# Node statistics taken in the first sums, six node tiles loaded ahead, and flags loaded in pieces, in a graph network kernel

### Which function is being tuned?

```python
def reference(x, src, dst, edge_attr, ...):
    h = maximum(layernorm(x), 0)
    agg = segment_sum(h[dst], src, N)            # first sums
    x = x + (relu((agg + h) @ W1 + b1) @ W2 + b2)   # node network
    h = maximum(layernorm(x), 0)
    y = h
    for l in range(5):
        a = leaky(y @ W1[l] + b1[l]) @ W2[l] + b2[l]
        e = leaky(edge_attr @ We1[l] + be1[l]) @ We2[l] + be2[l]
        agg = segment_sum(a[src] * e * dot_scale[l], dst, N)
        y = layernorm(y + agg * res_w[l]) * ln_g[l] + ln_b[l]
    return x + y
```

### What does the change do?

The statistics of all 98 node tiles are taken in the first sums: four tiles are loaded beside each body, into columns of `flags` that are not used yet, VectorE's `bn_stats` runs over them in two halves per body, and means and reciprocal roots of all nodes are made once at the end. The node network reads them, so its own statistics leave it; it has eight buffers and loads six tiles ahead, and loads a piece of `flags` in every fourth tile. Gathers run four bodies ahead rather than two, into four buffers, which also lie in `flags`. The two clearing stores ahead of the node network go to ScalarE's queue without waits between. In the layers one product and one sum over 512 columns replace eight operations of 64 columns, the sum one step later, and the gathers wait for the clearing of their own buffer.

```diff
-CREDIT = 4
+CREDIT = 8
...
+        def node_tiles(b, h):
+            for q in range(h * PER // 2, (h + 1) * PER // 2):
+                if not isinstance(b.i, int) or b.i * PER + q < BLK:
+                    tail = isinstance(b.i, int) and b.i * PER + q == FULL
+                    yield q, b.i * PER + q, TAIL if tail else P
...
+            def load_rows(b):
+                for h in (0, 1):
+                    sp.wait_ge(s[f"seen{h}"], b.prev)
+                    for q, tile, n in node_tiles(b, h):
+                        sp.dma_start(XS[0:n, q], x[bass.ds(tile * BN, n * NB), :].rearrange("(p g) f -> p g f", g=NB)).then_inc(xs_in[q], 16)
...
-            staged(sp, BODIES, (1, load), (0, store_e))
+            staged(sp, BODIES, (1, load), (0, load_rows), (0, store_e))
             sp.wait_ge(flags_out, 16)
             sp.wait_ge(agg_zeroed, 16 * CLEARS)
-            fv = flag_d.rearrange("(o a b c) -> o a b c", o=1, a=2, c=GRP)
-            for a in (0, 1):
-                sp.dma_start(flags[a * F:(a + 1) * F, :].rearrange("p (b c) -> p b c", c=GRP),
-                             fv[:, a, :, :].to_broadcast([F, BODIES, GRP])).then_inc(flags_in, 16)
...
-            steps = [(3, next_idx), (2, ready), (0, ready_to_add)]
+            steps = [(4, ready), (0, ready_to_add)]
             for k in range(0, ET, 2):
-                steps += [(0, add_one(k)), (0, add_one(k + 1)), (2, gather_one(k)), (2, gather_one(k + 1)), (0, landed(k)), (0, landed(k + 1))]
-            staged(pool, BODIES, *steps, (0, all_added))
+                steps += [(0, add_one(k)), (0, add_one(k + 1)), (4, gather_one(k)), (4, gather_one(k + 1)), (0, landed(k)), (0, landed(k + 1))]
+            staged(pool, BODIES, *steps, (0, all_added), (5, next_idx))
...
+            def node_stats(h):
+                def step(b):
+                    for q, tile, n in node_tiles(b, h):
+                        dve.wait_ge(xs_in[q], b.value("xs_in", (b.i + 1) * 16))
+                        at = tile * NB
+                        for g in range(NB):
+                            nc.vector.bn_stats(xst[0:n, bass.ds(at + g, 1), :].rearrange("p o c -> p (o c)"), XS[0:n, q, g, :])
+                    dve.drain()
+                    dve.sem_inc(s[f"seen{h}"], 1)
+                return step
+
+            def front_add(b):
                 dve.wait_ge(s["rels"], b.now)
                 dve.wait_ge(s["added"], b.older)
...
-            staged(dve, BODIES, (1, front), (0, find(0)), (0, find(1)), (0, find(2)), (1, passed_tiles))
+            staged(dve, BODIES, (1, front), (0, node_stats(0)), (1, front_add), (0, find(0)), (0, find(1)), (0, node_stats(1)), (0, find(2)), (1, passed_tiles))
...
+            nc.vector.tensor_tensor(means[:], xst[:, :, 1], xst[:, :, 4], ALU.add)
...
+            nc.vector.scalar_tensor_tensor(xdf[:], xm2[:], 1.0 / F, xdf[:], ALU.mult, ALU.add).then_inc(ns_var, 1)
...
-        X = sb("fm_X", [P, 4, NB, F])
-        A = sb("fm_A", [P, 4, NB, F])
+        X = sb("fm_X", [P, 8, NB, F])
+        A = sb("fm_A", [P, 8, NB, F])
...
+            def load_flags(b):
+                if b.c % 4:
+                    return
+                body = b.j * (b.turn // 4) + b.c // 4
+                of = flag_d.rearrange("(o a b c) -> o a b c", o=1, a=2, c=GRP)
+                for a in (0, 1):
+                    sp.dma_start(flags[a * F:(a + 1) * F, bass.ds(body * GRP, GRP)],
+                                 of[:, a, bass.ds(body, 1), :].rearrange("o b c -> o (b c)").to_broadcast([F, GRP])).then_inc(flags_in, 16)
...
-            staged(sp, BLK, (3, load), (0, store))
+            staged(sp, BLK, (6, load), (1, load_flags), (0, store), turn=8)
...
-                norm_stats(nc, dve, t, s, b, X[:, b.w], 0, NB, n).then_inc(s["stats"], 1)
-                norm_moments(nc, dve, t, s, b, NB, n)
-                nc.vector.scalar_tensor_tensor(t["ctr"][0:n], over(t["tw"][0:n], F), -0.5, X[0:n, b.w], ALU.mult, ALU.add).then_inc(s["centred"], 1)
+                mean = means[0:n, bass.ds(b.i * NB, NB)]
+                nc.vector.scalar_tensor_tensor(ctr[0:n], over(mean, F), -0.5, X[0:n, b.x], ALU.mult, ALU.add).then_inc(s["centred"], 1)
...
-            staged(act, BLK, (1, turned), (0, out_turned), (2, rstd), (1, back))
+            act.wait_ge(yclear, 1)
+            for u in (0, 1):
+                act.dma_start(x1_d[u * BN:(u + 1) * BN, :].rearrange("(p g) f -> p g f", g=NB), Y[:, u]).then_inc(y_out[u], 16)
+            staged(act, BLK, (1, turned), (0, out_turned), (1, back), turn=8)
...
-                for g in range(NB):
-                    last = nc.vector.scalar_tensor_tensor(ON[0:CP, b.u, g, :], NODE0[0:CP, g * F:(g + 1) * F], AL[:, b.u, g:g + 1],
-                                                          XN[:, b.w, g, :], ALU.mult, ALU.add)
-                last.then_inc(sn["out"], 1)
+                nc.vector.tensor_tensor(ON[0:CP, b.u], NODE0[0:CP, :].rearrange("p (g f) -> p g f", g=NB), over(AL[:, b.u, :], F),
+                                        ALU.mult).then_inc(sn["out"], 1)
+
+            def n_add(b):
+                dve.wait_ge(sn["out"], b.now)
+                nc.vector.tensor_tensor(ON[0:CP, b.u], ON[0:CP, b.u], XN[:, b.w], ALU.add).then_inc(sn["row"], 1)
...
-                        [(0, n_out), (1, stats_src), (1, stats_dst), (1, n_v(2)), (1, norm(S2)), (2, n_red(0)),
+                        [(0, n_out), (1, stats_src), (0, n_add), (1, stats_dst), (1, n_v(2)), (1, norm(S2)), (2, n_red(0)),
```

More of the change, by code:

```diff
@@ L38 @@
 CC = CHAIN // 2
+BN = P * NB
+BLK = FULL + 1
+PER = -(-BLK // BODIES)
 W1_C, W2_C, E1_C, E2_C, SH_C, ES_C, G_C, B_C, BIAS_C = 0, 128, 192, 320, 448, 576, 704, 768, 832
@@ L53, with __init__ @@
 SROW = L + 1
-CREDIT = 4
+CREDIT = 8
 class Body:
-    def __init__(self, eng, c, j, count, layer):
-        self.eng, self.i, self.u, self.w, self.known = eng, j * 4 + c, c % 2, c % 4, {}
-        self.c, self.j, self.count, self.layer = c, j, count, layer
+    def __init__(self, eng, c, j, count, layer, turn):
+        self.eng, self.i, self.u, self.w, self.x, self.known = eng, j * turn + c, c % 2, c % 4, c % 8, {}
+        self.c, self.j, self.count, self.layer, self.turn = c, j, count, layer, turn
     def value(self, key, x):
@@ L85 @@
     oldest = property(lambda self: self.at(4))
+    eighth = property(lambda self: self.at(8))
     def of(self, d):
@@ L93, in in2, with in8, staged @@
     def in2(self, m=1, more=0, skip=0):
-        uses = (self.layer - skip) * ((self.count + 1 - self.u) // 2) + self.j * 2 + self.c // 2 + 1
+        uses = (self.layer - skip) * ((self.count + 1 - self.u) // 2) + self.j * (self.turn // 2) + self.c // 2 + 1
         return self.value(("in2", m, more, skip), uses * (16 * m) + 16 * more)
     def in4(self, m=1, more=0, skip=0):
-        uses = (self.layer - skip) * ((self.count + 3 - self.w) // 4) + self.j + self.c // 4 + 1
+        uses = (self.layer - skip) * ((self.count + 3 - self.w) // 4) + self.j * (self.turn // 4) + self.c // 4 + 1
         return self.value(("in4", m, more, skip), uses * (16 * m) + 16 * more)
-def staged(eng, count, *stages, layer=0):
+    def in8(self, m=1):
+        return self.value(("in8", m), (self.j * (self.turn // 8) + self.c // 8 + 1) * (16 * m))
+def staged(eng, count, *stages, layer=0, turn=4):
     top = max(ahead for ahead, _ in stages)
@@ L113, in beside @@
                 if ahead not in bodies:
-                    bodies[ahead] = Body(eng, c + ahead, j, count, layer)
+                    bodies[ahead] = Body(eng, c + ahead, j, count, layer, turn)
                 step(bodies[ahead])
-    turns = (count - top) // 4
+    turns = (count - top) // turn
     for c in range(-top, 0):
@@ L120, in staged @@
     with eng.Fori(0, turns) as j:
-        for c in range(4):
+        for c in range(turn):
             beside(c, j, 0, count)
-    for c in range(count - 4 * turns):
-        beside(c, turns, 0, count - 4 * turns)
+    for c in range(count - turn * turns):
+        beside(c, turns, 0, count - turn * turns)
 def wait_apart(eng, passed, *waits):
@@ L244, in gnn_kernel @@
         flags = sb("flags", [P, BODIES * GRP])
+        means = sb("means", [P, BLK * NB])
+        rstds = sb("rstds", [P, BLK * NB])
         PS = [ctx.enter_context(nc.psum_tensor(f"bank{i}", [P, 512], fp32)) for i in range(4)]
@@ L518, in first_sums @@
     flip, ones, crossc = (v[k] for k in ("flip", "ones", "crossc"))
+    means, rstds = v["means"], v["rstds"]
     rhs, rcross, rlast, wrow, coefc = (v[k] for k in ("rhs", "rcross", "rlast", "wrow", "coefc"))
@@ L536, in first_sums @@
         E2 = sb("fs_E2", [P, L, GRP])
-        G = sb("fs_G", [P, 2, ET, F])
+        at = v["ZEROS"] + PER * NB * F + BLK * NB * 6
+        G = flags[:, at:at + 4 * ET * F].rearrange("p (w k f) -> p w k f", w=4, k=ET)
         H = sb("fs_H", [P, ET, F])
@@ L550, in first_sums @@
         t = norm_tiles(sb, ET, "fs")
+        at = v["ZEROS"] + PER * NB * F
```

(80 more changed lines are left out.)

12 lines of the change are left out of this document (3 added, 9 removed).

### Where does the old version spend its time?

The page is one execution under the profiler, slowest core; times in us unless marked ns, Lnnn a source line. Parts: engine busy times, 40 slices in busy tenths (PEclk is TensorE's granted clock), DMA queues, the critical chain, the costliest instruction groups (busy, mean ns, idle before and its releaser), DMA issues.

```text
span 3940.6 us, 56700 instructions
## 1 busy us (share of the span) xinstructions
PE 2497.5 (63%) x11786; PEld 1268.6 (32%) x11786; DVE 2540.3 (64%) x10962; ACT 2047.0 (52%) x5418; POOL 2059.2 (52%) x2017
## 2 busy tenths in 40 slices
PE   3677777717777457777667775777757777323332
PEld 3343434412222123333333442434424433111111
DVE  3444444418999567878678885888858888323232
ACT  0322222205666368888757774777747777322221
POOL 2577778720000277777154552545534553577776
PEclk9988888859999767777789997899879999666665
DMA  7444444354555323433233333233323333221210
GB/s 295 123 93 85 95 83 93 77 111 153 171 173 175 132 85 110 125 115 120 100 95 113 107 107 92 81 115 114 99 75 112 104 111 90 84 64 56 65 57 24
DMA packets 267872, 421.30 MB, mean 107 GB/s; under 512 B 109621, under 2 KB 120217, under 8 KB 265410
## 3 DMA queue, kind: packets, MB, share of 16 engines
q1 hardware_dynamic: 173862, 349.69, 27.3%
q0 software_dynamic: 80000, 36.56, 6.7%
q10 hardware_dynamic: 13808, 33.23, 2.2%
HBM read 242.38 MB, written 202.86 MB: 113 GB/s over the span
## 4 chain that ended last, share of the span: by engine, by line
PE 19%; DVE 16%; ACT 14%; issue 10%; POOL 3%; DMA 3%; DVEq 0%; ACTq 0%; POOLq 0%; SPq 0%
PE bank L1581 4%; PE banks L1625 3%; PE bank L1583 3%; ACT ly_NS L1728 2%; ACT ly_NS L1720 2%; ACT ly_SQ L1749 2%; DVE ly_t_st L1858 2%; DVE ly_ON L1932 2%; DVE ly_WT L1904 2%; ACT ly_HB L1690 2%; POOL ly_ST L1518 2%; PE banks L1574 2%; ACT ly_ST L1707 2%; DMA ly_ST<-st_d,ly_gi 2%; PE banks L1634 1%
## 5 line engine op out<-in xcount | busy, mean ns | idle before, releaser
L1518 POOL DMA_INDIRECT ly_ST<-st_d,ly_gi x800 | 862.1, 1078 | 663.8 <-DMA ly_ST<-st_d 343.6
L1625 PE MATMUL banks<-rhs,ly_TT 64*125 64x320 f32 x1600 | 387.3, 560 | 294.4 <-ACT ly_SQ L1749 269.7
L1505 POOL DMA_INDIRECT ly_X<-x_d,ly_gi x400 | 410.6, 1027 | 120.5 <-issue 120.2
L829 POOL DMA_INDIRECT agg_d<-fs_sums,fs_addi x200 | 328.1, 1640 | 194.2 <-DMA agg_d<-fs_sums,fs_addi 76.9
L1904 DVE TENSOR_REDUCE ly_WT<-ly_SQ 125x10 f32<-125x640 f32 x400 | 325.3, 813 | 107.1 <-ACT ly_SQ L1749 105.4
L1555 PE MATMUL bank<-ident,ly_ST 128*128 128x128 f32 x500 | 91.0, 312 | 352.8 <-DMA ly_ST<-st_d,ly_gi 328.7
L1858 DVE BATCH_NORM_STATS2 ly_t_st<-bank 128x6 f32<-128x64 f32 x1000 | 142.4, 215 | 250.5 <-PE bank L1604 250.4
L1625 PEld LDWEIGHTS banks<-rhs,ly_TT 64*125 64x125 f32 x1600 | 148.0, 212 | 481.5 <-issue 479.0
L1749 ACT ACTIVATE ly_SQ<-banks 125x640 f32<-125x640 f32 x400 | 277.7, 694 | 25.8 <-PE banks L1625 16.9
L1498 POOL COPY ly_gi<-srci 128x8 int32 (+1 forms) x25 | 5.1, 203 | 488.8 <-DVE ly_SS L1794 488.7
L835 POOL DMA_INDIRECT fs_G<-in_x_dram,fs_gi x200 | 220.5, 1102 | 61.6 <-issue 50.8
(11 more groups left out here) (346 smaller groups left out, 6599.5 us busy)
## 6 DMA issues: line engine op xcount, KB each, us to landing
ly_ST<-st_d SPq DMA_DIRECT2D x100, 512.0 KB, 5.6
st_d<-ly_NS SPq DMA_DIRECT2D x77, 512.0 KB, 6.3
e_d<-fs_E SPq DMA_DIRECT2D x125, 256.0 KB, 2.1
ly_E<-e_d SPq DMA_DIRECT2D x125, 256.0 KB, 8.3
st_d<-ly_NS SPq DMA_DIRECT2D x25, 1024.0 KB, 7.6
out_dram<-ly_ON SPq DMA_DIRECT2D x102, 250.0 KB
x_d<-fm_Y SPq DMA_DIRECT2D x99, 256.0 KB, 2.0
agg_d<-flags ACTq DMA_DIRECT2D x16, 1566.5 KB
```

The source lines that it names most:

```text
L829: pool.indirect_dma_start(out=agg_d, out_offset=bass.IndirectOffsetOnAxis(ap=addi[:, b.u, k:k + 1], axis=0), in_=sums[:, b.u, k, :], in_of ...
L1505: pool.indirect_dma_start(out=X1[:, b.w, k, :], out_offset=None, in_=x1_d, in_offset=bass.IndirectOffsetOnAxis(ap=gi[:, b.w, k:k + 1], axi ...
L1518: pool.indirect_dma_start(out=ST[:, b.w, k, :], out_offset=None, in_=st_rows, in_offset=bass.IndirectOffsetOnAxis(ap=gi[:, b.w, k:k + 1], ...
L1625: last = nc.tensor.matmul(NODE[a][0:CP, 0:LEAD], TT[a * F:(a + 1) * F, b.w, q * CP:(q + 1) * CP], rhs[a * F:(a + 1) * F, :], start=True, s ...
```

### How long did it take before?

| | |
|---|---|
| median of three runs | 3941.35 us |
| profiled execution: time, span | 3942.17 us, 3940.6 us |
| busy over the span | TensorE 63%, VectorE 64%, ScalarE 52%, GpSimd 52% |
| chain that ended last, by engine | TensorE 19%, VectorE 16%, ScalarE 14%, issue 10% |
| node output of the layers, L1932 | 800 operations of 275 ns, 162.1 us busy; 2% of the span on the chain |
| node network, about 882 to 1336 us | first loads at 879.1 us, last sum at 1335.1 us |
| GpSimd's last add of the first sums | issued at 858.5 us |

### Faster or slower?

Faster: a run takes 4.4% less time than it did.

The changed kernel takes 3769.04 us (3765.89 to 3771.35, four runs) against 3943.93 us in the same comparison, a ratio of 0.9555 with a 95% interval of 0.9539 to 0.9572: 175 us less.

The account below looks back on a forecast made before the run. VectorE was taken to pace the node network, TensorE after the change. The sum, 3941 - 103 - 30 - 4 + 25 - 5 - 15 = 3809 us, became a forecast of 3808 us, range 3760 to 3865 us.

Parts of the forecast that it names:

- 3.5 us per tile: Node network: without statistics on VectorE, TensorE's work bounds the stage; 98 tiles plus 5 of filling make 348 us, 103 less.
- the earlier start: Start of the node network: going in without two serial clearing stores saves about 4 us.
- The allowance above TensorE's work: Node network: 3.5 us per tile taken over TensorE's 3.34, with ScalarE's 1.10 us operation between its products almost hidden.
- TensorE's work itself: Node network: 3.34 us per tile, from 327.6 us of work for 98 tiles at a granted clock of 0.98.
- the deeper loads: Node network: transfers rise from 168 GB/s at a share of 0.50 to about 220 GB/s, which should fit.
- 10 us forecast: First sums: 30 us less by the flag load, 25 more by loads and statistics, about 5 back by gathers.
- Taking the flag load out of their end: End of the first sums: GpSimd's adds no longer wait 33.4 us for one landing; 30 us less.
- The added loads and statistics: First sums: 25.6 MB more loads and 32 more statistics operations per body cost 1 us per body or so, 25 us.
- the 5 us guessed for the gathers: First sums: gathers moved ahead of the first add give back about 5 us.
- the wide node output: Layers: replaces eight operations by one on the chain and one behind it; 15 us less.
- The feared other side: Strongest way to no gain: 25 first-sum bodies slow by 5 us each (125 us), node network gains only 30; about 3980 us.
- Its second part: Node network, in the way to no gain: transfers hold it at 4.3 us per tile, so only 30 us are gained.

### Why was the prediction right, and where its terms were off?

The forecast was 3808 us, 133 us less than before; the kernel takes 3769 us, 175 less, near the low end of the stated range. The direction and the order of the terms were right, and the three parts of the kernel can be compared one by one.

**The main cause is the node network: 473.7 us before, 352.9 after.** The prediction said that VectorE paced it with 4.6 us per tile, and that without the statistics TensorE would, at 3.5 us per tile. That held: with the statistics put back alone, and all else of the change kept, the stage took 464.7 us, so 112 of the 121 us hang on them. The pace became 3.35 us per tile (first to last output sum 871.1 to 1195.9 us, 97 steps), and 0.15 us less than the 3.5 in 98 tiles make about the 14 us by which this term fell short (107 forecast with the earlier start, 121 measured). The allowance above TensorE's work was right: 0.16 us forecast, 0.17 measured, about the 0.2 us that TensorE waits in each tile for ScalarE's operation between the products. Mis-sized was TensorE's work itself, taken over from the kernel before: its busy time for the same operations fell from 3.34 to 3.18 us per tile (311.9 us for 98). It did so only where TensorE hardly waits: it was 326.4 us with the statistics put back and 323.9 us with loads three tiles ahead. The earlier start was to save 4 us; VectorE's first operation on a tile came 5.1 us into the stage instead of 8.3.

**What the prediction left out is that the statistics alone would not have done it.** It counted the deeper loads only as traffic that fits. With loads three tiles ahead instead of six the stage took 398.8 us and the kernel 3812 us: 46 of the 121 us need both. Three tiles ahead is not three tiles of time. A load is issued behind the store of a tile, and that store waits for the tile's last sum, two tiles behind the point where VectorE first reads; the real lead is one tile. In the one tile followed, the load was there some 4.8 us after that sum's start. VectorE came to read it, by an estimate from the pace, 5.3 us after that start at the old 4.6 us per tile (1.7 us of waits for loads in all from 890 to 1330 us), and 4.0 us after it at the new one: it waited 69 us. The traffic did fit, 247 GB/s at a DMA share of 0.74.

**The first sums: 10 us forecast, 18.6 measured, by the terms that were named.** Taking the flag load out of their end was to give 30 us. With that part changed alone GpSimd's wait of 33.4 us became 2.3 us, so the term was 31 us, and the pieces cost the node network nothing (471.7 against 473.7 us); the stage ended 35.4 us earlier, but 4.3 of these stood there before the load was issued. The added loads and statistics were to cost 25 us and cost 21 to 24 (855.4 to 858.4 us to the node network with them, 834.2 without); GpSimd stayed the engine that the stage waits for, idle almost only between its own issues and landings. What is left, 4.4 us (838.6 with the flag load alone moved, 834.2 with the early gathers as well), has the size of the 5 us guessed for the gathers, but executions of the same code differ by as much as 3 us, so it is not shown to be theirs.

**The layers: 15 us forecast, 31.6 measured, and the step that failed is the mechanism.** The prediction credited the wide node output, one product and one sum in place of eight narrow operations, with all of it. In the kernel before VectorE stood idle for 33.5 us at 12 returns of its loop in the three middle layers, with nothing to wait for. In the changed kernel those waits are gone because its instructions lie elsewhere in VectorE's program: during each wait one packet of instructions is fetched, and the middle layers fetch 101 such packets in the kernel before and 38 in the changed one. With 178 tiny clears put into the kernel before, in VectorE's idle time, the waits vanished and the kernel took 3925.64 us instead of 3944.49; with 85 put into the changed kernel they came back, 41.4 us of them, and it took 3819.96 us instead of 3769.04. The step from the kernel before to its moved copy is 11.3 us of the layers, and from there to the changed kernel 20.3 us. Where the waits stay, the wide output brings nothing: the layers took 2590.9 us with the statistics put back and 2609.5 us in the changed kernel with the 85 clears, against 2592.9 us before. So the shares depend on the order: taken first, the place gives 11.3 us and the wide output 20.3; taken second, the place gives 29.6 us and the wide output 2.0. That the change moved the loop into a good place was luck; in a bad one the same kernel took 3819.96 us, 51 us more. The other change to the layers, gathers that wait only for their own buffer, was not run alone and shows no gain: the wide output alone, on the kernel before, brought the layers to 2556.2 us, the whole change to 2561.3.

**The feared other side did not come.** Loads and addressed statistics were to cost 5 us per body at worst; 21 to 24 us over 25 bodies is about 0.9 us. Its second part, transfers that hold the node network at 4.3 us per tile, did not come either: at 247 GB/s the pace was 3.35 us.

Not settled: how far the lower granted clock of TensorE (0.84 with the waits, 0.88 without, in the three middle layers of the changed kernel) is a second cost of the waits. In the kernel before the clock there was 0.88 with the waits and 0.87 without, so they do not set it alone.

### What carries over to other kernels?

When the pacing engine of a stage is relieved, ask at once what the next pace demands of the loads: a depth counted in tiles is worth only the time from the event that frees the issue to the first read, here one tile out of three. A bulk load that nobody needs yet should not stand where another queue's small transfers are waited for one by one. And before a gain of some tens of microseconds in a long loop is put down to an edit, look for waits without a releaser at the loop's return, and compare how many packets the instruction queue moved: an edit that changes the length of an engine's program can make or remove them anywhere behind it.

### What did the runs show of the hardware?

Returns of a long VectorE loop can cost about 3 us each, by the place of the loop in the program. In each of these waits, 48 in the four kernels that have them in the middle layers, one packet of 8192 bytes starts on the queue that fetches instructions, and VectorE goes on 2.2 to 2.4 us after that start. The loop of the middle layers has 330 instructions in the kernel before and 306 in the changed one, counted in VectorE's program as built; counted from the program's start in blocks of 256, its last instruction lies at 192 (before), 200 (statistics put back) and 197 (changed, moved) where the waits occur, and at 112 (changed), 114 (wide output alone) and 114 (before, moved) where they don't. The loop of the first layer ends between 163 and 251 in all kernels but the moved kernel before, and waits at its four returns in each (11.1 us in all in the changed kernel); in the moved kernel before it ends at 111 but stretches over three blocks, and waits 11.0 us.

The Trainium skill, "Runtime: NRT & Kernel Launch", section "Instruction fetch mechanics", says that instructions are fetched ahead in order, in blocks of 256 (16 KiB) within a window of two, and that a taken branch to a target outside the window stalls for the fetch of its block. The traces agree that the place decides and that the return stalls for a fetch. They differ in the size: the packets fetched at these returns have half the bytes of such a block. By the two-block window alone the loop of the kernel before, which spans two blocks as counted from the program's start, would not have to wait; it does, 12 times, so the window has moved on by the time the loop ends, or the blocks begin elsewhere, or they are smaller. No run here shows which. An estimate from the positions of these loops in the eight programs as built speaks for smaller ones: in blocks of 256 no common start of the blocks lets just the loops that wait span more than two, while in blocks of 128 a common start exists with which the middle loops that wait span four, those that don't span three, and the first layer's loops, 391 to 415 instructions, four or five. No run tested it.

A bulk load can hold up a small transfer of another queue for longer than it takes itself. In the kernel before, from 797 to 860 us (KB each, median us from issue to landing):

```profile
flags<-flag_d SPq DMA_DIRECT2D x2, 3200.0 KB, 26.2
...
agg_d<-fs_sums,fs_addi POOLq DMA_INDIRECT x12, 3.1
```

Beside these two loads the landing of one pair of GpSimd's adds was waited for 33.4 us; without them the longest such wait there was 2.6 us. The Trainium skill, "DMA: Bandwidth & Descriptors", section "Queues, rings and completion order", has each DMA engine take turns between queues packet by packet; this case does not show the adds getting such turns.
